# Row maxima spread by products with a repeated column, and a new order in the last pair of heads of a perceiver block

## The chip, the cores and the metric

The kernel runs on one core of a Trainium2 chip. Each core has five engines with their own queues: TensorE (PE), VectorE (DVE), ScalarE (ACT), GpSimd (POOL) and SyncE (SP, DMAs only). The metric is the time of one execution on the device, in microseconds (us).

## The reference

One block of a perceiver on 256 rows of 256 channels, in float32: a cross-attention over 4416 keys (4096 of a context, 64 of a prompt, 256 of the rows themselves), a causal self-attention with 16 heads, and a mixture of eight experts. All three have a residual and a layer norm ahead. The change is in the first part only:

```
q = layernorm(x) @ w_q                      # 8 heads of 64
ctx = [context, prompt @ w_prompt, layernorm(x) @ w_img]
k, v = ctx @ w_k, ctx @ w_v
attn = softmax(q k^T / 8)                   # 256 x 4416 for each head
x = x + (attn v) @ w_out + b_out
```

## The kernel before

The eight heads are worked in four **pairs** (0 to 3), the keys in nine **chunks** of 512 (the last has 320). A chunk is two **units** of two key tiles of 128, so a pair has 18 units; unit u of the program is 18 p + j. Queries stand on the free axis: scores of a unit fill one PSUM bank for each head of the pair, 128 keys by 2 x 256 queries.

The softmax needs the maximum of each query's row ahead of its exponentials. So one pair ahead TensorE computes "looks": products of the high parts of queries and keys with the queries on partitions (`looks`, L1224), and VectorE reduces each to one column (`look_max`, L877). When all chunks of the next pair are looked at, `pair_max` (L881) reduces them to m4, 128 queries by four columns (two heads, two halves of the queries). To subtract maxima from scores they must lie along the free axis and be the same on every partition: VectorE multiplies the identity with each column, four times, which gives four diagonal matrices (`diag`, L886), and TensorE multiplies a matrix of ones with them (`spread_max`, L1231). ScalarE copies the bank to `mb` (`mb_copy`, L643).

Then for each unit: TensorE's scores (`scores`, L1302, three products of high and low parts for each head and tile, which are 12 for a full unit), VectorE subtracts `mb` (`sub_unit`, L929) into one of five buffers `ering`, ScalarE takes the exponential in place (`exp_unit`, L683), TensorE multiplies with the values (`attend`, L1317) into the bank PV, and GpSimd adds the unit to `esum` (L555; `esum_odd` in pairs 1 and 3) for the denominators. Units in `DIRECT` (pairs 0 and 2) have the subtraction on TensorE instead. In the last pair some chunks' sums, `PE_QUADS`, are products with ones on TensorE into the bank DEN (L1330); what GpSimd adds is listed in `SUMMED`. At a pair's end `spread_den` (L1343) sums `esum` over the partitions, ScalarE copies the value sums out of PV (`sums_out`, L697), and VectorE divides in five steps during the next pair (`invert`, L942 and L949), or at once in the last (`den_copy` L935, `normalise_last`).

The order of every engine is written out in loops over p and g (chunk), with semaphores between the engines. In pairs 0 to 2 a step g also has the keys (L1214) and looks of the next pair, and from pair 1 chunk 2 on to pair 2 chunk 1 the values of the second half of the heads (L1203). Score banks are taken in turn from a ring of seven banks, of five in pair 3; `takes` says which release each bank waits for. A buffer of `ering` is free for unit u when unit u-5 is multiplied with the values and summed (`place_free`).

Of the kernel before, what the change touches and what calls it, by code (L numbers as in the profile page):

```python
# [15 lines left out]
F32 = mybir.dt.float32  # L16
# [52 lines left out]
PE_QUADS = (1, 3, 5, 7, 8)  # L69
# [49 lines left out]
def perceiver(nc, x, ctxT, promptT, w_prompt, w_img, w_q, w_k, w_v, w_out, b_out, wdT, ups, w_c,  # L119
              gate_w, base_wgu, base_wd, exp_wgu, exp_wd, rope, out):  # L120
    with ExitStack() as stack:
# [44 lines left out]
        onesr = at("onesr", [P, P], F32R)  # L166
# [14 lines left out]
        diag = at("diag", [P, 512], F32R)  # L181
# [5 lines left out]
        m4 = at("m4", [P, 2, 4], F32)  # L187
# [127 lines left out]
        dg_ready, mb_done, mb_ready = sem("dg_ready"), sem("mb_done"), sem("mb_ready")  # L315
# [59 lines left out]
        for p in range(PAIRS):  # L375
            if p + 1 == PAIRS:
                ring.remove(6)
            for g in range(NCH):
# [10 lines left out]
                if p and g == 2:  # L389
                    takes(("den", p - 1), den_kept, p)  # L390
                if ahead:
                    takes_looks(p + 1, next_chunk(g), 1)
                takes_scores(p * NU + 2 * g + 1)
        quads_free = last_use[6]
# [178 lines left out]
        def _(act):  # L573
# [155 lines left out]
            act.wait_ge(pv_done, PAIRS * JT)  # L729
            for m, src in ((mask4[:, :, :], mask[:, P:2 * P].rearrange("p (a k) -> p a k", a=1).broadcast_to([P, 4, P])),  # L730
# [83 lines left out]
        def _(dve):  # L814
# [60 lines left out]
            def look_max(p, c, k):  # L875
                dve.wait_ge(pr_done, looked(p, c, k) + 1)
                dve.tensor_reduce(mx[:, k, c:c + 1], bank_at["look", p, c, k][:, 0:keys_of(c)], AX_X, ALU.max).then_inc(pr_max, 1)  # L877

            def pair_max(p):
                dve.wait_ge(pr_max, 4 * NCH * (p + 1))  # L880
                link(dve.tensor_reduce(m4[:, p % 2, :], mx[:, :, :], AX_X, ALU.max))  # L881
                if p:
                    dve.wait_ge(mb_done, p)
                for i in range(4):
                    k = 2 * (i % 2) + i // 2
                    dve.tensor_scalar(diag[:, i * P:(i + 1) * P], ident[:, :], m4[:, p % 2, k:k + 1], None,  # L886
                                      ALU.mult).then_inc(dg_ready, 1)

            def up_projections():
# [8 lines left out]
                dve.tensor_copy(onesr[:, :], ones[:, :]).then_inc(gsel_ready, 1)  # L898
# [247 lines left out]
        def _(pe):  # L1146
            mm = pe.matmul

            def keep_busy(o, n):

                for i in range(n):
                    mm(o[:, 0:P], onesr[:, :], negr[:, :], start=True, stop=True)
# [74 lines left out]
            def spread_max(p):  # L1227

                ps = bank_free("spread", p)
                pe.wait_ge(dg_ready, 4 * (p + 1))  # L1230
                mm(ps[:, :], onesr[:, :], diag[:, :], start=True, stop=True).then_inc(mb_done, 1)  # L1231
# [89 lines left out]
            def attend_chunk(p, c):  # L1321
# [3 lines left out]
                if p == PAIRS - 1 and c in PE_QUADS:  # L1325
                    if c == PE_QUADS[0]:
                        pe.wait_ge(*quads_free)
                    for t in tiles_of(c):
                        r, g = rows_of(t), t % 4
                        ins = mm(DEN[32 * g:32 * g + 32, :], ones[0:r, 0:32], ering[(p * NU + t // 2) % RING][0:r, :, t % 2, :],  # L1330
                                 start=(c == PE_QUADS[0]), stop=(t + 4 >= JT))
# [17 lines left out]
            for p in range(PAIRS):  # L1349
                for g in range(NCH):  # L1350
# [10 lines left out]
                    if p and g == 2:  # L1361
                        spread_den(p - 1)
                    if u:
# [3 lines left out]
                    scores(u + 1)  # L1367
            attend_chunk(PAIRS - 1, NCH - 1)
# [239 lines left out]
```

## Time and profile before

Three runs took 462.95, 459.44 and 461.23 us, the median is 461.23.

| | |
|---|---|
| profiled execution, its own time | 459.42 us |
| its span, first to last instruction | 457.6 us |
| busy: PE, DVE, ACT, POOL | 431.8, 340.0, 251.5, 163.0 us |
| share of the chain that ended last | PE 86%, ACT 5%, DVE 5%, POOL 3% |
| granted TensorE clock, mean | 0.985 |

How to read it: a busy PE need not be at its peak, since products are pipelined and weight loads (PEld) run beside them. The granted clock is a share of full speed, 1.00 for 2.4 GHz and 0.50 for 1.2 GHz. In the page's 40 slices it is below 0.9 in two alone, the 11th (0.6) and the 22nd (0.8).

Columns of the views below. One line's instructions: line, engine, operation, names, count, then the duration in ns as least/median/most, the first and last start in us, and the forms. Timeline: start and length in us, engine, line, operation, out<-in, shapes, count, and in brackets how long the engine was idle before and who ended that. Chain: start, length, engine, tile, line. Windows: stretch and its length, then busy us (and instructions) of PE, PEld, DVE, ACT and POOL, the granted clock, the DMA engines' share and GB/s. Pair 0 runs from about 65 us, pair 1 from 118, pair 2 from 192 and pair 3 from 247 to 294 us.

### The profile page before, as it was taken

What the parts mean: (1) busy time and instruction counts of PE and PEld (TensorE: products, weight loads), DVE (VectorE), ACT (ScalarE), POOL (GpSimd) and SP (SyncE); (2) the same over time, 40 slices, a digit from 0 to 9 for tenths busy, and PEclk for the clock granted to TensorE, in tenths of its full rate; (3) what the DMA queues carried; (4) which work ended last, traced back from release to release, by engine and by line L of the source; (5) the groups of instructions that cost most, each with busy time, mean ns of one, the idle gap of its engine ahead of it and who ended that gap; (6) DMA issues with size and microseconds to landing.
All of it is one profiled execution on the core that took longest, in us unless ns stands there. A gap on an engine that the chain in (4) does not pass through costs nothing.

```text
span 457.6 us, 9067 instructions
## 1 busy us (share of the span) xinstructions
PE 431.8 (94%) x3552; PEld 348.2 (76%) x3552; DVE 340.0 (74%) x635; ACT 251.5 (55%) x511; POOL 163.0 (36%) x101
## 2 busy tenths in 40 slices
PE   3999989999799999999996889899999999999997
PEld 2787766666477878776663556388999999999997
DVE  4588648888667678868996466355867889998883
ACT  4575374444254545444443464527957795776651
POOL 2455006888265565447885455410000000000000
PEclk9999999999699999999998999999999999999999
DMA  8990000000000000010000000499000554660000
GB/s 230 250 286 3 0 1 1 1 1 1 2 1 0 1 2 1 0 47 2 1 1 0 1 1 1 147 308 363 5 1 1 196 196 147 222 217 5 1 1 24
DMA packets 18922, 30.64 MB, mean 67 GB/s; under 512 B 2432, under 2 KB 14208, under 8 KB 18880
## 3 DMA queue, kind: packets, MB, share of 16 engines
q1 hardware_dynamic: 18752, 29.79, 21.0%
q8 instruction: 29, 0.48, 0.5%
q0 software_dynamic: 128, 0.26, 0.2%
q14 instruction: 13, 0.11, 0.1%
HBM read 29.79 MB, written 0.26 MB: 66 GB/s over the span
## 4 chain that ended last, share of the span: by engine, by line
PE 86%; ACT 5%; DVE 5%; POOL 3%; issue 1%; DMA 1%; DVEq 0%; POOLq 0%; ACTq 0%
PE bank L1317 13%; PE bank L1214 10%; PE bank L1302 10%; PE bank L1203 8%; PE bank L1513 5%; PE bank L1518 5%; PE bank L1514 5%; PE bank L1224 4%; PE bank L1536 3%; PE bank L1535 3%; ACT ering L683 3%; PE bank L1538 2%; PE bank L1421 2%; POOL esum L555 2%; PE bank L1390 2%; DVE ering L929 1%
## 5 line engine op out<-in xcount | busy, mean ns | idle before, releaser
L929 DVE TENSOR_TENSOR ering<-bank,mb 128x512 f32<-128x512 f32 (+1 forms) x128 | 79.3, 666 | 33.4 <-PE bank L1302 31.2
L877 DVE TENSOR_REDUCE mx<-bank 128x1 f32<-128x512 f32 (+1 forms) x144 | 87.6, 659 | 21.5 <-PE bank L1224 21.3
L683 ACT ACTIVATE ering<-ering 128x512 f32<-128x512 f32 (+1 forms) x128 | 74.4, 614 | 35.3 <-DVE ering L929 35.2
L555 POOL TENSOR_TENSOR esum<-esum,ering 128x1024 f32<-128x1024 f32 (+1 forms) x32 | 74.4, 2324 | 15.3 <-ACT ering L683 12.8
L1317 PE MATMUL bank<-ering,v 128*64 128x256 f32 (+1 forms) x560 | 73.0, 398 | 4.7 <-ACT ering L683 2.8
L1302 PE MATMUL bank<-qh,ks 64*128 64x256 f32 (+1 forms) x560 | 65.6, 293 | 0.7 <-DVE ering L929 0.7
L555 POOL TENSOR_TENSOR esum_odd<-esum_odd,ering 128x1024 f32<-128x1024 f32 (+1 forms) x22 | 51.4, 2338 | 38.0 <-ACT ering L683 37.7
L635 ACT ACTIVATE ks<-bank 128x512 fp32r<-128x512 f32 (+1 forms) x36 | 20.9, 580 | 76.4 <-PE bank L1214 76.4
L1317 PEld LDWEIGHTS bank<-ering,v 128*64 128x64 f32 (+1 forms) x560 | 37.4, 139 | 31.9 <-ACT ering L683 10.5
L1302 PEld LDWEIGHTS bank<-qh,ks 64*128 64x128 f32 (+1 forms) x560 | 48.9, 188 | 12.0 <-issue 9.9
L1513 PE MATMUL bank<-xh,gu_l 128*128 128x256 f32 x180 | 47.2, 284 | 0.0
L1514 PE MATMUL bank<-xh,gu_h 128*128 128x256 f32 x180 | 47.1, 283 | 0.0
L1302 PE MATMUL bank<-ql,ks 64*128 64x256 f32 x280 | 40.1, 282 | 0.0
L1518 PE MATMUL bank<-xl,gu_h 128*128 128x256 f32 x180 | 36.4, 284 | 0.0
L1513 PEld LDWEIGHTS bank<-xh,gu_l 128*128 128x128 f32 x180 | 34.5, 192 | 0.1
L1514 PEld LDWEIGHTS bank<-xh,gu_h 128*128 128x128 f32 x180 | 34.5, 192 | 0.0
L873 DVE TENSOR_TENSOR ks<-bank,ks 128x512 fp32r<-128x512 f32 (+1 forms) x36 | 23.9, 665 | 14.0 <-ACT ks L635 13.7
L1224 PE MATMUL bank<-ks,qh 64*128 64x512 f32 (+1 forms) x144 | 30.9, 445 | 0.5 <-DVE ks L873 0.4
L787 ACT ACTIVATE hid_h<-hid 128x256 fp32r<-128x256 f32 (+1 forms) x54 | 22.3, 413 | 16.1 <-DVE hid L1086 11.1
L1535 PE MATMUL bank<-wd_h,hid_h 128*128 128x256 f32 x108 | 30.1, 283 | 0.0
L1536 PE MATMUL bank<-wd_l,hid_h 128*128 128x256 f32 x108 | 30.1, 283 | 0.0
L1007 DVE TENSOR_TENSOR gu_l<-wgu,gu_h 128x1024 fp32r<-128x1024 f32 (+1 forms) x18 | 26.8, 1491 | 2.2 <-ACT gu_h L725 1.4
(213 smaller groups left out, 956.2 us busy)
## 6 DMA issues: line engine op xcount, KB each, us to landing
wgu<-exp_wgu SPq DMA_DIRECT2D x8, 1408.0 KB, 6.3
wd<-exp_wd SPq DMA_DIRECT2D x8, 640.0 KB, 7.5
wdt_s<-wdT SPq DMA_DIRECT2D x3, 1024.0 KB, 11.5
raw<-ctxT SPq DMA_DIRECT2D x3, 512.0 KB, 9.1
wgu<-base_wgu SPq DMA_DIRECT2D x1, 1408.0 KB, 6.2
raw<-ctxT SPq DMA_DIRECT2D x5, 256.0 KB, 8.4
wd<-exp_wd SPq DMA_DIRECT2D x16, 64.0 KB, 7.4
wd<-base_wd SPq DMA_DIRECT2D x1, 640.0 KB, 7.5
```

What stands on the lines that cost most here:

```text
L555: pool.tensor_tensor(acc_e, acc_e, ering[n % RING][0:r, :, part, :], ALU.add).then_inc(summed, 1)
L683: act.activation(e, e, ACT.Exp, scale=XD ** -0.5).then_inc(e_ready, 1)
L877: dve.tensor_reduce(mx[:, k, c:c + 1], bank_at["look", p, c, k][:, 0:keys_of(c)], AX_X, ALU.max).then_inc(pr_max, 1)
L929: dve.tensor_tensor(ering[u % RING][0:r, h, 0:n, :], bank_at["scores", u, h][0:r, 0:n * T].rearrange("p (n t) -> p n t", n=n), top_of, ALU ...
L1214: ins = mm(ps[:, 0:w], s[:, cols], m[:, chunk], start=(t == 0), stop=(t == len(terms) - 1))
L1224: mm(to[h][:, 0:w], qh[head(h), p, qt * P:(qt + 1) * P], high[head(h)], start=True, stop=True).then_inc(pr_done, 1)
L1302: ins = mm(to[h][0:r, t * T:(t + 1) * T], k[head(h)], q[head(h), p, :], start=(i == 0 and u not in DIRECT), stop=(i == 2))
L1317: ins = mm(PV[64 * h:64 * h + 64, 0:T], v[0:r, jt, d0:d0 + XD], ering[u % RING][0:r, h, t, :], start=(jt == 0), stop=(jt == JT - 1))
L1513: mm(o, parts[ct][1], xh[:, ct, :], start=(ct == 0), stop=False)
L1514: mm(o, parts[ct][0], xh[:, ct, :], start=False, stop=False)
L1518: ins = mm(o, parts[ct][0], xl[:, ct, :], start=False, stop=(ct == CC - 1))
L1535: mm(o, hh, wh, start=(i == 0), stop=False)
```

## The change

Three things. The maxima are spread by four products whose first operand is one column of m4, repeated 128 times, and whose second is the identity (`eyer`); the diagonal matrices and the tile of ones go, and m4 is written as float32r. In the last pair both units of a chunk are scored before the value products of the chunk before (but for the first chunk), and the denominators of pair 2 are summed one unit later. In the last pair three chunks (2, 5, 8) have their sums on TensorE instead of five (1, 3, 5, 7, 8). ScalarE waits for the last sum ahead of its masks, which lie where a buffer of `ering` was.

```diff
--- before.py
+++ after.py
@@ -66,7 +66,7 @@
 LOOK_ORDER = [(c, k) for c in (NCH - 1, *range(NCH - 1)) for k in range(4)]
 
 NU = 2 * NCH
-PE_QUADS = (1, 3, 5, 7, 8)
+PE_QUADS = (2, 5, 8)
 SUMMED = [p * NU + j for p in range(PAIRS) for j in range(NU) if p + 1 < PAIRS or j // 2 not in PE_QUADS]
 
 DIRECT = {p * NU + 2 * g for p in (0, 2) for g in (1, 3, 5, 7)}
@@ -163,7 +163,7 @@
         ident = at("ident", [P, P], F32)
         mask = at("mask", [P, 2 * P], F32)
         ones = at("ones", [P, P], F32)
-        onesr = at("onesr", [P, P], F32R)
+        eyer = at("eyer", [P, P], F32R)
         negr = at("negr", [P, P], F32R)
         gsel = at("gsel", [P, XD], F32)
         RING = 5
@@ -178,13 +178,12 @@
         rden = at("rden", [P, T], F32)
         diag_at = base + top[0]
         esum = [at("esum", [P, 2, 2, T], F32), esum_odd]
-        diag = at("diag", [P, 512], F32R)
         ot_at = base + top[0]
         ot = at("ot", [P, PAIRS, T], F32)
         xs = at("xs", [P, TT, C], F32)
         bb = at("bb", [P, C], F32)
         mx = at("mx", [P, 4, NCH], F32)
-        m4 = at("m4", [P, 2, 4], F32)
+        m4 = at("m4", [P, 2, 4], F32R)
         st = at("st", [P, TT, 6], F32)
         ag = at("ag", [P, TT, 2], F32)
         sd = at("sd", [P, TT], F32)
@@ -312,7 +311,7 @@
         kp_done, khi, klo = sem("kp_done"), sem("khi"), sem("klo")
         den_kept = sem("den_kept")
         pr_done, pr_max = sem("pr_done"), sem("pr_max")
-        dg_ready, mb_done, mb_ready = sem("dg_ready"), sem("mb_done"), sem("mb_ready")
+        top_ready, mb_done, mb_ready = sem("top_ready"), sem("mb_done"), sem("mb_ready")
         st_done, mid_ready, e_ready, pv_done = sem("st_done"), sem("mid_ready"), sem("e_ready"), sem("pv_done")
         rden_ready = sem("rden_ready")
         summed = sem("summed")
@@ -386,11 +385,13 @@
                     takes_looks(p + 1, next_chunk(g), 0)
                 if p and g == 0:
                     takes(("spread", p), mb_ready, p + 1)
-                if p and g == 2:
+                if ahead and p and g == 2:
                     takes(("den", p - 1), den_kept, p)
                 if ahead:
                     takes_looks(p + 1, next_chunk(g), 1)
                 takes_scores(p * NU + 2 * g + 1)
+                if not ahead and g == 2:
+                    takes(("den", p - 1), den_kept, p)
         quads_free = last_use[6]
 
         def hi_lo(p, lo, hi):
@@ -727,6 +728,7 @@
 
             load_table(ACT.Sqrt)
             act.wait_ge(pv_done, PAIRS * JT)
+            act.wait_ge(summed, len(SUMMED))
             for m, src in ((mask4[:, :, :], mask[:, P:2 * P].rearrange("p (a k) -> p a k", a=1).broadcast_to([P, 4, P])),
                            (mask2[:, :, :], mask[:, :].rearrange("p (a k) -> p a k", a=1).broadcast_to([P, 2, 2 * P])),
                            (identr[:, :], ident[:, :])):
@@ -873,18 +875,14 @@
                 dve.tensor_tensor(low, bank_at["keys", p, c][:, 0:w], high.bitcast(F32), ALU.subtract).then_inc(klo, 1)
 
             def look_max(p, c, k):
+                if p and c == NCH - 1:
+                    dve.wait_ge(top_ready, p)
                 dve.wait_ge(pr_done, looked(p, c, k) + 1)
                 dve.tensor_reduce(mx[:, k, c:c + 1], bank_at["look", p, c, k][:, 0:keys_of(c)], AX_X, ALU.max).then_inc(pr_max, 1)
 
             def pair_max(p):
                 dve.wait_ge(pr_max, 4 * NCH * (p + 1))
-                link(dve.tensor_reduce(m4[:, p % 2, :], mx[:, :, :], AX_X, ALU.max))
-                if p:
-                    dve.wait_ge(mb_done, p)
-                for i in range(4):
-                    k = 2 * (i % 2) + i // 2
-                    dve.tensor_scalar(diag[:, i * P:(i + 1) * P], ident[:, :], m4[:, p % 2, k:k + 1], None,
-                                      ALU.mult).then_inc(dg_ready, 1)
+                dve.tensor_reduce(m4[:, p % 2, :], mx[:, :, :], AX_X, ALU.max).then_inc(top_ready, 1)
 
             def up_projections():
 
@@ -895,7 +893,7 @@
                         dst = bd[:, :, 16:24].rearrange("p h (m two) -> p h m two", two=2)
                         src = bd[:, :, 8:16].rearrange("p h (m two) -> p h m two", two=2)
                         dve.tensor_copy(dst[:, :, :, k], src[:, :, :, 1 - k]).then_inc(bd_ready, 1)
-                dve.tensor_copy(onesr[:, :], ones[:, :]).then_inc(gsel_ready, 1)
+                dve.tensor_copy(eyer[:, :], ident[:, :]).then_inc(gsel_ready, 1)
                 dve.tensor_scalar(negr[:, :], ones[:, :], -1.0 / XD, None, ALU.mult).then_inc(gsel_ready, 1)
 
             for c in range(NCH):
@@ -1149,7 +1147,7 @@
             def keep_busy(o, n):
 
                 for i in range(n):
-                    mm(o[:, 0:P], onesr[:, :], negr[:, :], start=True, stop=True)
+                    mm(o[:, 0:P], eyer[:, :], negr[:, :], start=True, stop=True)
 
             def transposed(n, xn):
 
@@ -1227,8 +1225,11 @@
             def spread_max(p):
 
                 ps = bank_free("spread", p)
-                pe.wait_ge(dg_ready, 4 * (p + 1))
-                mm(ps[:, :], onesr[:, :], diag[:, :], start=True, stop=True).then_inc(mb_done, 1)
+                pe.wait_ge(top_ready, p + 1)
+                for i in range(4):
+                    k = 2 * (i % 2) + i // 2
+                    ins = mm(ps[:, i * P:(i + 1) * P], m4[:, p % 2, k:k + 1].broadcast_to([P, P]), eyer[:, :], start=True, stop=True)
+                ins.then_inc(mb_done, 1)
 
             def fold(i):
 
@@ -1328,7 +1329,7 @@
                     for t in tiles_of(c):
                         r, g = rows_of(t), t % 4
                         ins = mm(DEN[32 * g:32 * g + 32, :], ones[0:r, 0:32], ering[(p * NU + t // 2) % RING][0:r, :, t % 2, :],
-                                 start=(c == PE_QUADS[0]), stop=(t + 4 >= JT))
+                                 start=(c == PE_QUADS[0]), stop=(t == max(i for q in PE_QUADS for i in tiles_of(q) if i % 4 == g)))
                     ins.then_inc(quad_done, 1)
 
             def spread_den(p):
@@ -1358,13 +1359,17 @@
                         looks(p + 1, next_chunk(g), 0)
                     if p and g == 0:
                         spread_max(p)
-                    if p and g == 2:
+                    if ahead and p and g == 2:
                         spread_den(p - 1)
-                    if u:
+                    if u and (ahead or g == 0):
                         attend_chunk(*before(p, g))
                     if ahead:
                         looks(p + 1, next_chunk(g), 1)
                     scores(u + 1)
+                    if g == 2 and not ahead:
+                        spread_den(p - 1)
+                    if g and not ahead:
+                        attend_chunk(*before(p, g))
             attend_chunk(PAIRS - 1, NCH - 1)
             spread_den(PAIRS - 1)
```

VectorE where pair 0 ends (`ks_54` and `ks` are keys of the next pair, `m_92` and `m_91` the maxima m4, `mx` the looks' maxima). Before:

```order
L877 TENSOR_REDUCE mx<-bank 128x1 x4
L929 TENSOR_TENSOR ering_78<-bank,mb 64x256 x2
L881 TENSOR_REDUCE m_92<-mx 128x4
L886 TENSOR_SCALAR diag<-ident,m_92 128x128 x4
L873 TENSOR_TENSOR ks_54<-bank,ks_54 128x320
L877 TENSOR_REDUCE mx<-bank 128x1 x2
L929 TENSOR_TENSOR ering_79<-bank,mb 128x512 x2
L877 TENSOR_REDUCE mx<-bank 128x1 x2
```

and now:

```order
L881 TENSOR_REDUCE mx<-bank 128x1 x4
L927 TENSOR_TENSOR ering_78<-bank,mb 64x256 x2
L885 TENSOR_REDUCE m_91<-mx 128x4
L875 TENSOR_TENSOR ks_54<-bank,ks_54 128x320
L881 TENSOR_REDUCE mx<-bank 128x1 x2
L927 TENSOR_TENSOR ering_79<-bank,mb 128x512 x2
L881 TENSOR_REDUCE mx<-bank 128x1 x2
```

The four diagonal products are gone between the maxima and the keys of the next pair.

TensorE at the start of pair 3, from the last value product of pair 2 (`ering_79`) to pair 3's first ones (`ering_58`, `ering_76`); `qh,ks` and `ql,ks` are scores, 12 products in a unit. Before:

```order
L1317 MATMUL bank<-ering_79,v 64x256 x2
L1302 MATMUL bank<-qh,ks 128x256 x2
L1302 MATMUL bank<-ql,ks 128x256 x2
L1302 MATMUL bank<-qh,ks 128x256 x4
L1302 MATMUL bank<-ql,ks 128x256 x2
L1302 MATMUL bank<-qh,ks 128x256 x4
L1302 MATMUL bank<-ql,ks 128x256 x2
L1302 MATMUL bank<-qh,ks 128x256 x4
L1302 MATMUL bank<-ql,ks 128x256 x2
L1302 MATMUL bank<-qh,ks 128x256 x2
L1317 MATMUL bank<-ering_58,v 64x256 x4
L1317 MATMUL bank<-ering_76,v 64x256 x4
```

and now, from the fifth row of scores behind the same value product:

```order
L1303 MATMUL bank<-ql,ks 128x256 x2
L1303 MATMUL bank<-qh,ks 128x256 x4
L1303 MATMUL bank<-ql,ks 128x256 x2
L1303 MATMUL bank<-qh,ks 128x256 x4
L1303 MATMUL bank<-ql,ks 128x256 x2
L1303 MATMUL bank<-qh,ks 128x256 x4
L1303 MATMUL bank<-ql,ks 128x256 x2
L1303 MATMUL bank<-qh,ks 128x256 x4
L1303 MATMUL bank<-ql,ks 128x256 x2
L1303 MATMUL bank<-qh,ks 128x256 x2
L1318 MATMUL bank<-ering_58,v 64x256 x4
L1318 MATMUL bank<-ering_76,v 64x256 x4
```

Nine rows of scores, which are two units or 24 products, stand between the value products before; now it is thirteen rows, three units or 36 products (the first four of them stand ahead of the rows shown). From there on each later step has one unit's lead more.

GpSimd in pair 3, from its first sum to its memsets (`ering0` to `ering4` are the five buffers). Before:

```order
L551 TENSOR_TENSOR esum_odd_57<-ering4_58,ering0_76 128x1024
L555 TENSOR_TENSOR esum_odd_57<-esum_odd_57,ering3_79 128x1024
L555 TENSOR_TENSOR esum_odd_57<-esum_odd_57,ering4_58 128x1024
L555 TENSOR_TENSOR esum_odd_57<-esum_odd_57,ering2_78 128x1024
L555 TENSOR_TENSOR esum_odd_57<-esum_odd_57,ering3_79 128x1024
L555 TENSOR_TENSOR esum_odd_57<-esum_odd_57,ering1_77 128x1024
L555 TENSOR_TENSOR esum_odd_57<-esum_odd_57,ering2_78 128x1024
L558 MEMSET v2_123 128x2x16
```

and now:

```order
L552 TENSOR_TENSOR esum_odd_57<-ering4_58,ering0_76 128x1024
L556 TENSOR_TENSOR esum_odd_57<-esum_odd_57,ering1_77 128x1024
L556 TENSOR_TENSOR esum_odd_57<-esum_odd_57,ering2_78 128x1024
L556 TENSOR_TENSOR esum_odd_57<-esum_odd_57,ering0_76 128x1024
L556 TENSOR_TENSOR esum_odd_57<-esum_odd_57,ering1_77 128x1024
L556 TENSOR_TENSOR esum_odd_57<-esum_odd_57,ering2_78 128x1024
L556 TENSOR_TENSOR esum_odd_57<-esum_odd_57,ering3_79 128x1024
L556 TENSOR_TENSOR esum_odd_57<-esum_odd_57,ering1_77 128x1024
L556 TENSOR_TENSOR esum_odd_57<-esum_odd_57,ering2_78 128x1024
L556 TENSOR_TENSOR esum_odd_57<-esum_odd_57,ering3_79 128x1024
L556 TENSOR_TENSOR esum_odd_57<-esum_odd_57,ering4_58 128x1024
L559 MEMSET v2_122 128x2x16
```

Four sums more: seven rows become eleven.

## Rows read from the trace of the kernel before

**Rows 1.** One line's instructions: VectorE's diagonal products (L886) and last product (L949).

```profile
L886 DVE TENSOR_SCALAR diag<-ident,m x16: 274/281/1369, 58.2 to 246.5; 128x128 fp32r<-128x128 f32 x16
...
L949 DVE TENSOR_TENSOR ot<-pvs,rden x3: 424/425/1716, 171.3 to 278.6; 128x256 f32<-128x256 f32 x3
```

**Rows 2.** Timeline: pair 0 to 1, pair 1 to 2, and twelve filler products later.

```profile
114.98 0.17 DVE L881 TENSOR_REDUCE m<-mx 128x4 f32<-128x36 f32 x1
...
115.19 2.59 DVE L886 TENSOR_SCALAR diag<-ident,m 128x128 fp32r<-128x128 f32 x4
...
117.93 0.76 PE L1231 MATMUL bank<-diag,onesr 128*128 128x512 f32 x1 [2.65 <-DVE diag L886]
...
191.19 0.19 PEld L1231 LDWEIGHTS bank<-diag,onesr 128*128 128x128 f32 x1 [0.17 <-DVE ks L873]
...
299.29 1.64 PE L1152 MATMUL bank<-negr,onesr 128*128 128x128 f32 x12
```

**Rows 3.** The chain that ended last, at the same two places.

```profile
113.74 2.38 POOL esum L555
...
116.11 1.68 DVE diag L886 x3
...
123.50 2.44 PE bank L1214 x5
...
194.77 1.35 PE bank L1214 x5
```

**Rows 4.** Windows, all engines, with TensorE's granted clock.

```profile
118.00:122.00 4.00, 4.00 (x15) 1.67 (x17) 2.27 (x5) 1.82 (x3) 0.00 (x0) 0.50 0.00 0
...
247.00:250.50 3.50, 3.50 (x15) 1.17 (x15) 1.29 (x2) 1.82 (x3) 0.00 (x0) 0.51 0.00 0
...
250.50:254.00 3.50, 1.71 (x28) 1.53 (x27) 2.41 (x4) 1.69 (x4) 0.33 (x1) 1.00 0.00 0
```

**Rows 5.** Timeline, pair 2 to 3.

```profile
244.01 0.17 DVE L881 TENSOR_REDUCE m<-mx 128x4 f32<-128x36 f32 x1
...
246.93 0.66 PE L1231 MATMUL bank<-diag,onesr 128*128 128x512 f32 x1 [3.58 <-DVE diag L886]
...
247.53 3.02 PE L1317 MATMUL bank<-ering,v 128*64 128x256 f32 x12
...
253.96 1.95 PE L1317 MATMUL bank<-ering,v 128*64 128x256 f32 x16 [1.79 <-ACT pvs L697]
...
255.84 0.39 PE L1302 MATMUL bank<-qh,ks 64*128 64x256 f32 x2
```

**Rows 6.** Timeline, two steps of pair 3.

```profile
270.42 0.39 PE L1302 MATMUL bank<-qh,ks 64*128 64x256 f32 x2
...
271.54 2.48 DVE L929 TENSOR_TENSOR ering<-bank,mb 128x512 f32<-128x512 f32 x4 [2.19 <-PE bank L1302]
...
272.05 1.08 PE L1317 MATMUL bank<-ering,v 128*64 128x256 f32 x8
...
273.54 1.08 PE L1317 MATMUL bank<-ering,v 128*64 128x256 f32 x8 [0.41 <-ACT ering L683]
...
273.57 2.39 POOL L555 TENSOR_TENSOR esum_odd<-esum_odd,ering 128x1024 f32<-128x1024 f32 x1 [1.55 <-ACT ering L683]
...
274.56 0.39 PE L1302 MATMUL bank<-qh,ks 64*128 64x256 f32 x2
...
278.04 0.54 DVE L942 RECIPROCAL rden<-den 128x64 f32<-128x64 f32 x1
...
279.65 0.39 PE L1302 MATMUL bank<-qh,ks 64*128 64x256 f32 x2
```

**Rows 7.** Timeline, the end of pair 3.

```profile
290.84 0.65 PE L1317 MATMUL bank<-ering,v 64*64 64x256 f32 x4 [0.37 <-ACT ering L683]
...
291.42 2.02 PE L1330 MATMUL bank<-ering,ones 128*32 128x512 f32 x6
...
293.48 0.69 DVE L935 COPY den<-bank 128x512 f32<-128x512 f32 x1 [3.15 <-PE bank L1330]
```

## The prediction

> **What bounds the kernel now.** I read the page's slices first: TensorE is busy nearly throughout, so only a stretch where it waits, or an instruction that it loses, can move the end. Then the waits and the chain, for the stretches where it does wait (67 to 292 us, the attention over nine chunks of keys for four pairs of heads), and last the timeline of three of them: the steps from pair 0 to 1, from pair 2 to 3, and pair 3.
>
> *Pair 0 to 1.* VectorE has the maxima at 115.15 us, then spends 2.59 us on four diagonal products, and TensorE, which has nothing else to do in its order, starts the spreading product at 117.93 after 2.65 us of idleness [rows 2]. One such product takes 0.28 us alone but 1.37 at worst [rows 1], and the chain passes from a GpSimd sum, 113.74 to 116.12, to the diagonal products [rows 3]: they stand behind a sum on GpSimd. From then on TensorE works at half its clock: granted 0.50 (1.2 GHz) in 118 to 122 us [rows 4]. The next chunk's key products take 2.44 us; behind the step from pair 1 to 2 they take 1.35 [rows 3].
>
> *Pair 2 to 3* repeats it: maxima at 244.18, spreading at 246.93 after 3.58 us idle, clock 0.51 until 250.5 [rows 4, 5]. *Pair 1 to 2* does not: value projections for the next half fill TensorE, and its spreading product waits 0.17 us at most [rows 2].
>
> *Pair 3* has no look-ahead work. A step of one chunk is 24 score products (270.42 to 272.05, 1.63 us), eight value products, a wait of 0.41 us for ScalarE's exponentials, eight more: 4.14 us from 270.42 to 274.56, and 5.09 with the eight sums of ones, 274.56 to 279.65 [rows 6]. VectorE subtracts four halves in 2.48 us of it, GpSimd adds one unit in 2.39 [rows 6]. TensorE waits because the chunk's second unit (2g+1), whose exponentials the second half needs, was scored only one unit earlier.
>
> **The change, part by part.** A difference of under 1% (4.6 us) can't be told from none here.
>
> (a) *Diagonal products gone, pair 0 to 1.* The maxima are ready at 115.15 instead of a diagonal at 117.78; TensorE has just ended its look products, so the spread starts at 115.3: 2.6 us. The four new products of 128 columns: twelve of that width and type take 1.64 us elsewhere, so four take 0.55, against 0.76 for the old one [rows 2]: nothing. A first operand with a repeated column is in no row; at the least it costs what a full one does, at the most I let it cost as much again as the whole product, 0.5 us each time; I take 0, since the load is the same 128 by 128. From the spread to the next key products it was 5.57 us (117.93 to 123.50); the same stretch at full clock is 3.58 (191.19 to 194.77) [rows 2, 3]. With TensorE never idle over 0.3 us I let the clock stay, which gives 2.0, and 1.1 more in the key products (2.44 against 1.35). Their chain goes on through the copy, the exponentials and the first value product of pair 1, none of which is on TensorE's clock. Behind that, TensorE's order decides again. Sum 5.7.
>
> (b) *Pair 0 start:* the spread stands behind folds, and its copy behind ScalarE's copies of weights: 0. *Pair 1 to 2:* 0.1.
>
> (c) *Pair 2 to 3.* Spread at 244.3 instead of 246.93: 2.6. The twelve value products behind it took 3.02 us at half clock [rows 5]; sixteen take 1.88 at full (253.96 to 255.84) [rows 5], so twelve take 1.4, 1.6 saved. Then ScalarE decides: spread, copy of the maxima, subtractions, exponentials of unit 1, and the copy out of the value sums, for which pair 3's first value product waits. I follow these: copy of the maxima from 245.0, subtractions of unit 0 from 245.65; TensorE scores unit 1 from 246.4 to 247.2, its exponentials end 249.4, the copy 249.8, the first value product starts at 249.9 instead of 253.96: 4.0 in all. TensorE is idle for 1.0 us at 243.35, and again near 249; a gap of 1.79 at 252 did not lower the clock [rows 4, 5].
>
> (d) *Pair 3, order.* In (d) and (e) both kernels' first value product of pair 3 is set to 253.96. The scores of both units now stand ahead of the value products. At the first step the scores of unit 3 move into that wait for the copy: 0.81 (half of 1.63). Afterwards the exponentials that a value product needs have a whole step of lead: subtractions start 1.1 us into a step (271.54); the wait shows the first unit's exponentials ready 2.0 us later (273.54), the second's follow 1.24 behind, 1.78 with the reciprocal that now stands between them (0.54): ready at 4.9 us; needed at 3.51 + 1.63 + 0.94 = 6.1 [rows 6]. A step becomes 1.63 + 1.88 = 3.51 instead of 4.14: 0.62 for each of six. In the last one the wait of 0.37 before the last value tile goes, with its restart 0.5 [rows 7]. Banks: unit u's scores take those of u-2 and u-3, subtracted 0.8 us before; the ring of five exponentials is released by value products one step earlier. Both hold. Sum 0.8 + 3.7 + 0.5 = 5.0.
>
> (e) *Sums of ones on three chunks instead of five:* two blocks of eight products, each the difference of the two steps, 0.99 with rounding: 2.0. What they did goes to GpSimd: four more sums of 2.39, eleven in all. Behind chunks 1, 4 and 7 it is late, since two chunks bring 9.6 us in 7.0 us, but every third chunk is free and three steps last 11.5. Last four: first unit ready at 274.8, done at 284.4. TensorE's own last sums start at 284.35 (7.05 before 291.4) and the closing product follows VectorE's copy, which came 2.06 after their start, 293.48 [rows 7], and lasts 0.7: 287.1. GpSimd has 2.7 us to spare, so I cost it at nothing; ScalarE's new wait for it, before the masks, is covered by its table load.
>
> Sum: 5.7 + 0.1 + 4.0 + 5.0 + 2.0 = **16.8 us**. The profiled execution took 459.42, so 442.6; the median shown is 1.8 higher, and I forecast **443.5**.
>
> **Two rules of the Trainium skill.** The trace has VectorE's product of two SBUF tiles (ot) at 0.42 us, and at 1.72 where it begins at 171.3 beside a GpSimd sum [rows 1]. With more sums in pair 3 it may meet one: ready at 274.65, the sum at 274.8; a loss is bounded by 0 and 1.3 us, and I take 0 because GpSimd idles then. The Trainium skill, "SBUF — State Buffer", Who interferes with whom, says that the one that starts first keeps the shared pair for its whole instruction and that a DVE instruction with two SBUF inputs contends with one of GpSimd that reads SBUF; both rows agree, and by it GpSimd would be what waits.
>
> The clock fell after 2.65 us idle at one place and 3.6 at the other, and stayed at a gap of 1.79; it stayed low through the key products that end at 125.94 at the one, 8 us, and until 250.5 at the other, 3.5 [rows 3, 4]. So where it falls is not the gap's length alone. The Trainium skill, "TensorE: Matmul & The Clock Gate", What's actually happening, says that the monitor's window runs freely and does not start with the kernel; by it, in other executions the fall lies elsewhere or is missing, which speaks against part of my gain. That is the first rival.
>
> **The rivals.**
> 1. *The clock falls all the same at the boundaries (or was not low in the median run of before).* For: TensorE still idles 1.0 us and again 1.0 in pair 2 to 3, and works thinly around it. Against: the gap of 1.79. Then 3.1 and about 1.5 of (a) and (c) are missing: 446 to 448. Chance 0.22.
> 2. *Pair 3 isn't set by TensorE's order:* a copy, bank or exponential holds each step at 4.1. For: VectorE's reciprocal now stands between the subtractions; against: 1.2 us of slack. Gain of (d) shrinks to about 1.3: 447.2. Chance 0.14.
> 3. *The spread doesn't get cheaper:* a repeated column is read so slowly, 1.2 us more for each of four, that the 9.7 us of (a) and (c) are lost; with 2 the result is within 1%, 457. Nothing in the rows shows such loads. Chance 0.04.
> 4. *Slower: GpSimd becomes the bound of pair 3.* Its last four sums have 12.4 us until the closing product, so from 3.1 us each (2.39 now) they decide, and through the ring they then hold VectorE's subtractions and TensorE. To end over 1% late, eleven sums from about 244 (the start of pair 3, 9.8 earlier) must last beyond 299, the old 294.3 of the closing product plus 4.6: 5.0 each; the result is then 464 or more. Only sums that are locked out by VectorE each time could do that, and the subtractions, which run beside them today, don't. Chance 0.03.
>
> My forecast has 0.57: 443.5, on its own 440 to 446.5. With rivals 1 and 2 the range is **440 to 450** (both together give 451). Faster by over 1%: 0.93; within: 0.04; slower: 0.03.
>
> **What would show it.** (a), (c): the spreading products start within 0.5 us of the maxima; clock 1.00 in the 10 us behind each; the first value product of pair 3 comes 5.6 us after its spread instead of 7.0. (d): steps of 3.5 us in pair 3, no wait of value products for exponentials after the first. (e): two steps of 4.5, GpSimd's last sum over 2 us before VectorE's copy of the sums. Wrong, if the clock shows 0.5 at a boundary, if steps are above 3.8, or if a closing product waits for GpSimd.

## The result, and the profile after

The changed kernel takes **443.82 us** (four runs, 443.33 to 444.39); the kernel before, run in between on the same chip, 460.68 (459.44 to 462.95). The ratio is 0.963, with a 95% interval of 0.959 to 0.967: 16.9 us less. The forecast was 443.5, with 440 to 450 as its range.

The head of the page of the changed kernel: span, busy time, slices.

```profile
span 441.4 us, 9061 instructions
...
PE 423.5 (96%) x3548; PEld 347.0 (79%) x3548; DVE 331.5 (75%) x619; ACT 251.2 (57%) x511; POOL 172.5 (39%) x105
...
PEclk9999999999999999999999999999999999999999
```

The profiled execution took 443.40 us, its span is 16.2 us shorter, and the two slices of 0.6 and 0.8 in the clock's row of before are gone. GpSimd is busy 9.5 us more, its four new sums.

The timeline of the changed kernel at the step from pair 0 to 1 and from pair 2 to 3 (columns: start, duration, engine, line, operation, output and inputs, count, idle time ahead of it and its releaser):

```profile
115.19 0.17 DVE L885 TENSOR_REDUCE m<-mx 128x4 fp32r<-128x36 f32 x1
...
115.51 0.63 PE L1231 MATMUL bank<-eyer,m 128*128 128x128 f32 x4
116.07 1.66 PE L1318 MATMUL bank<-ering,v 128*64 128x256 f32 x12
...
122.67 0.65 PE L1318 MATMUL bank<-ering,v 128*64 128x256 f32 x4 [0.90 <-ACT pvs L698]
...
238.82 0.17 DVE L885 TENSOR_REDUCE m<-mx 128x4 fp32r<-128x36 f32 x1
239.14 0.63 PE L1231 MATMUL bank<-eyer,m 128*128 128x128 f32 x4 [0.97 <-DVE m L885]
239.70 1.66 PE L1318 MATMUL bank<-ering,v 128*64 128x256 f32 x12
...
244.27 0.36 ACT L698 ACTIVATE pvs<-bank 128x256 f32<-128x256 f32 x1
...
244.78 0.87 PE L1318 MATMUL bank<-ering,v 128*64 128x256 f32 x6 [1.06 <-ACT pvs L698]
```

The four products with the repeated column take 0.63 us together and start 0.15 us behind the end of the maxima (115.36 and 238.99) at both places. The twelve value products behind them take 1.66 us, where before they took 3.02 [rows 5]. Pair 3's first value product comes 5.64 us after the spread (before 7.03). The chain of waits in between (columns: start, duration, what, count):

```profile
239.77 1.59 PE bank L1318 x12
...
241.37 0.96 PE bank L1303 x12
...
242.41 0.70 DVE ering L927
...
243.14 0.62 ACT ering L684
...
244.27 0.37 ACT pvs L698
```

Windows of the changed kernel, from both places on (columns: window, its length, busy time and instructions of PE, PEld, DVE, ACT and POOL, granted clock, DMA share, GB/s):

```profile
116.00:122.00 6.00, 5.60 (x47) 3.48 (x45) 4.74 (x10) 3.21 (x6) 1.58 (x2) 1.00 0.01 3
...
238.00:244.00 6.00, 4.74 (x56) 3.42 (x52) 3.87 (x9) 3.44 (x7) 3.20 (x2) 1.00 0.01 3
...
244.00:250.00 6.00, 5.22 (x56) 3.96 (x58) 4.32 (x8) 4.26 (x10) 5.22 (x3) 1.00 0.00 0
```

TensorE's granted clock is 1.00 (2.4 GHz) where before it was 0.50 [rows 4].

**Pair 3.** In the chain of waits its steps begin at 251.10, 255.59, 259.09, 262.59, 267.10 and 270.59: 3.50 us each, 4.50 where sums of ones are in them. From the first value product to the closing sums it is 30.42 us (244.78 to 275.20), before 37.46. GpSimd's sums and the end of pair 3 in the changed kernel's timeline:

```profile
256.63 1.29 DVE L927 TENSOR_TENSOR ering<-bank,mb 128x512 f32<-128x512 f32 x2 [1.60 <-POOL esum_odd L556]
...
265.42 0.43 DVE L947 TENSOR_TENSOR ot<-pvs,rden 128x256 f32<-128x256 f32 x1
265.67 9.98 POOL L556 TENSOR_TENSOR esum_odd<-esum_odd,ering 128x1024 f32<-128x1024 f32 x4 [1.49 <-ACT ering L684]
...
268.14 2.48 DVE L927 TENSOR_TENSOR ering<-bank,mb 128x512 f32<-128x512 f32 x4 [1.09 <-POOL esum_odd L556]
...
275.20 2.02 PE L1331 MATMUL bank<-ering,ones 128*32 128x512 f32 x6
...
277.27 0.69 DVE L933 COPY den<-bank 128x512 f32<-128x512 f32 x1 [3.72 <-PE bank L1331]
...
278.11 1.08 PE L1344 MATMUL bank<-esum_odd,ones 128*64 128x256 f32 x8 [0.88 <-DVE den L933]
```

GpSimd is done at 275.65, 2.46 us ahead of the closing product, which waits for VectorE's copy. VectorE, not TensorE, waits twice for a buffer that GpSimd still reads. Both of these subtractions begin 1.11 us behind the first scores of their step (255.52 and 267.03 in the timeline), as they do in a step where they wait for the scores (260.10, step from 259.02: 1.08), so the two waits delay nothing.

### The profile page after: what moved, and what is told of

It reads as the page before. It is cut to its first block, busy times and chain, and to the rows that moved or that the text cites. A ratio compares the mean times of both kernels' runs of the same rounds, so it can differ in the third digit from the quotient of the medians.

```text
span 441.4 us, 9061 instructions
## 1 busy us (share of the span) xinstructions
PE 423.5 (96%) x3548; PEld 347.0 (79%) x3548; DVE 331.5 (75%) x619; ACT 251.2 (57%) x511; POOL 172.5 (39%) x105
## 4 chain that ended last, share of the span: by engine, by line
PE 90%; DVE 4%; ACT 3%; issue 1%; DMA 1%; POOL 1%; DVEq 0%; POOLq 0%; ACTq 0%
PE bank L1318 14%; PE bank L1303 11%; PE bank L1212 10%; PE bank L1201 8%; PE bank L1518 5%; PE bank L1523 5%; PE bank L1519 5%; PE bank L1222 5%; PE bank L1541 3%; PE bank L1540 3%; PE bank L1543 2%; PE bank L1426 2%; PE bank L1395 2%; PE bank L1168 1%; PE bank L1445 1%
## 5 line engine op out<-in xcount | busy, mean ns | idle before, releaser
L556 POOL TENSOR_TENSOR esum_odd<-esum_odd,ering 128x1024 f32<-128x1024 f32 (+1 forms) x26 | 61.0, 2345 | 28.0 <-ACT ering L684 26.6
L1318 PE MATMUL bank<-ering,v 128*64 128x256 f32 (+1 forms) x560 | 68.8, 386 | 2.0 <-ACT pvs L698 2.0
L1303 PE MATMUL bank<-qh,ks 64*128 64x256 f32 (+1 forms) x560 | 64.2, 289 | 0.9 <-DVE ering L927 0.8
L1303 PEld LDWEIGHTS bank<-qh,ks 64*128 64x128 f32 (+1 forms) x560 | 48.0, 184 | 10.4 <-issue 7.9
```

The source lines that it names most:

```text
L556: pool.tensor_tensor(acc_e, acc_e, ering[n % RING][0:r, :, part, :], ALU.add).then_inc(summed, 1)
L1303: ins = mm(to[h][0:r, t * T:(t + 1) * T], k[head(h)], q[head(h), p, :], start=(i == 0 and u not in DIRECT), stop=(i == 2))
L1318: ins = mm(PV[64 * h:64 * h + 64, 0:T], v[0:r, jt, d0:d0 + XD], ering[u % RING][0:r, h, t, :], start=(jt == 0), stop=(jt == JT - 1))
```

## The experiments

Each kernel's runs alternate with runs of the kernel before, or stand beside them on one chip. Which granted clock the kernel before had moves its own time: its 13 runs beside e1 to e4 took 458.9 us at 0.988, 459.5 to 459.6 at 0.985, 460.1 to 460.4 at 0.981, and 462.3 to 463.4 at 0.977 and 0.978; on other chips it took 459.0 at 0.988, 460.2 and 461.1 at 0.981, and 462.2 to 463.3 at 0.977 and 0.978. The changed kernel always had 1.00. So a ratio to before holds this too, and where it matters I compare at equal clock, among runs beside each other.

**The parts apart.** Theory: the gains add up, (a) to (c) from the spread, (d) from the order, (e) from the sums. Rival: one part carries the others.

*e1_spread_only*: the changed kernel with the old order of pair 3, and

```
-PE_QUADS = (2, 5, 8)
+PE_QUADS = (1, 3, 5, 7, 8)
```

> The changed kernel with the old order of pair 3 and the old five chunks of sums of ones: only the spread of the maxima is new. Theory (three independent parts; this one is wait plus clock): faster than before by 5.5 at pair 0 to 1 and 4.0 at pair 2 to 3, 9.5 us together, so about 451; the granted clock is 1.00 throughout; steps of pair 3 stay at 4.1 and 5.1 us. Rival (the clock falls by the free-running window, not because of this wait): 5 us, about 455.5, with 0.5 somewhere in the clock row. Rival (the parts are worth something only together): under 5 us.

451.28 us (451.02 to 451.46), ratio 0.977 (0.972 to 0.983), clock 1.00. Its span is 8.2 us shorter, and its first pair began 1.1 later than in the trace of before, which has nothing to do with the edit: 9.3. From it to the changed kernel it is another 7.5 by the medians, and 7.03 in the stretch from pair 3's first value product to the closing sums (37.45 us in e1's trace, 245.76 to 283.21; forecast 7.0). Behind the spread its timeline reads:

```profile
240.12 0.63 PE L1229 MATMUL bank<-eyer,m 128*128 128x128 f32 x4 [0.96 <-DVE m L883]
...
245.76 1.95 PE L1316 MATMUL bank<-ering,v 128*64 128x256 f32 x16 [1.78 <-ACT pvs L696]
```

The first value product comes at the same distance, 5.64, as in the changed kernel; what the new order gives the first step is score products in that wait of 1.78 us.

*e2_order_only*: before, with the new order of pair 3 in both engines' programs.

```
-                    if u:
+                    if u and (ahead or g == 0):
                         attend_chunk(*before(p, g))
...
                     scores(u + 1)
+                    if g and not ahead:
+                        attend_chunk(*before(p, g))
```

> The kernel before, with only the new order of pair 3 (both units' scores ahead of the value products, the denominators of pair 2 one unit later); diagonal products and five chunks of sums of ones stay. Theory: 5.0 us faster, about 455.7; steps of 3.5 and 4.5 us, no wait of value products for exponentials; first value product of pair 3 to the last sums of ones 32.4 us instead of 37.5. Rival (the order gains only with GpSimd's new load or the early boundary): under 2 us.

455.57 us (455.19 to 455.88), ratio 0.986 (0.981 to 0.992), all runs at a clock of 0.981: 4.7 less than before's runs at that clock. Its steps are of 3.5 and 4.5 us, and from pair 3's first value product to the closing sums it is 32.64 us (255.14 to 287.78; expected 32.4, before 37.46). The chain of waits of e2, in pair 3 (columns: start, duration, what, count):

```profile
251.06 4.14 PE bank L1304 x36
255.20 2.05 PE bank L1319 x16
```

The 36 scores ahead of the first value product run at half clock here (4.14 us; 2.35 in e8, below), so part of the first step's gain goes to the clock.

*e3_quads_only*: before, with chunks 2, 5 and 8 summed on TensorE (and the closing flag of each group of rows, and ScalarE's wait for the sums, to fit).

```
-PE_QUADS = (1, 3, 5, 7, 8)
+PE_QUADS = (2, 5, 8)
```

> The kernel before, with only the new set of chunks whose sums are on TensorE (2, 5, 8 instead of 1, 3, 5, 7, 8); order and diagonal products stay. Theory: two blocks of eight products go, 2.0 us faster, about 458.7; GpSimd has eleven sums in a pair of steps of 4.1 us and ends over 3 us ahead of the closing product. Rival (four more sums on GpSimd hold VectorE's buffers): no gain, steps behind chunks 3, 4, 6, 7 above 4.2 us.

A median of 461.04 over ten runs (458.40 to 461.51) against 460.36 for before, ratio 0.998 (0.994 to 1.001): nothing to be seen. Sorted by clock it is otherwise: three runs at 0.981 take 458.40 to 458.48 where before takes 460.1 to 460.4, so 1.9 us less; seven at 0.978 take 460.6 to 461.5 where before takes 462.9 to 463.4. Windows of e3:

```profile
246.00:248.00 2.00, 0.40 (x1) 0.29 (x1) 1.46 (x3) 0.00 (x0) 1.17 (x1) 0.50 0.00 0
...
252.00:254.00 2.00, 2.00 (x22) 1.89 (x18) 0.97 (x2) 0.24 (x1) 0.00 (x0) 0.50 0.03 8
254.00:256.00 2.00, 0.78 (x6) 0.47 (x6) 1.60 (x3) 2.00 (x5) 0.88 (x1) 0.50 0.00 0
256.00:258.00 2.00, 2.00 (x13) 1.21 (x11) 0.00 (x0) 0.29 (x1) 1.86 (x2) 0.50 0.00 0
```

Up to pair 3 e3's TensorE has the same instructions as before's, and idles the same time ahead of the spread (3.57 us, before 3.58); yet the clock is at half from 246 to 258 us, in the trace of before only until 250.5 [rows 4]. The gains, 9.3 for e1 (by the spans, before's at 0.985) and 4.7 and 1.9 for e2 and e3 (by runs at equal clock), are 15.9 together, against 16.2 us between the spans of before and after: within some tenths of a us the parts add.

**Is the clock's fall made by the idleness?** *e4_fillers*: before, with filler products ahead of the wait for the diagonal ones.

```
                 ps = bank_free("spread", p)
+                keep_busy(ps, {1: 17, 3: 24}.get(p, 0))
                 pe.wait_ge(dg_ready, 4 * (p + 1))
```

> The kernel before, with 17 and 24 products of 128 columns, into the bank that the spread then overwrites, while TensorE waits for the diagonal matrices of pairs 1 and 3: the wait stays, its idleness goes. Theory (idleness lowered the clock, and half clock cost 3.1 and 1.5 us): clock 1.00 behind both boundaries, 4 to 4.6 us faster, about 456.3; the spread starts where it did. Rival (clock falls for another reason, or lies off the path): clock 0.5 again or no change in time.

454.81 us (454.71 to 456.00), ratio 0.986 (0.980 to 0.991), clock 1.00. The diagonal products are as late as before, but its timeline has full speed behind them:

```profile
243.93 0.50 PE L1232 MATMUL bank<-diag,onesr 128*128 128x512 f32 x1 [0.69 <-DVE diag L886]
244.36 1.66 PE L1318 MATMUL bank<-ering,v 128*64 128x256 f32 x12
...
249.44 0.87 PE L1318 MATMUL bank<-ering,v 128*64 128x256 f32 x6 [1.79 <-ACT pvs L697]
```

So it is the idle TensorE that lowers the clock: 4.5 us by the spans, 5.5 by the medians (expected 4 to 4.6), over a quarter of the whole gain, can be had without touching the maxima.

**Is the lock with GpSimd what made the diagonal products late?** *e5_no_last_sums*: before, without GpSimd's sums of the last chunk of pairs 0 to 2. It leaves these keys out of the denominators, so its result is not the reference's.

```
-... if p + 1 < PAIRS or j // 2 not in PE_QUADS]
+... if (j // 2 < NCH - 1 if p + 1 < PAIRS else j // 2 not in PE_QUADS)]
```

> The kernel before without GpSimd's sums of the last chunk of keys in pairs 0, 1 and 2 (they are left out of the denominators, to which 1 is added), so that nothing runs on GpSimd while VectorE makes the diagonal products. Theory (the products stand behind GpSimd's sums): all sixteen take 0.28 us, four 1.1 instead of 2.6; the spread of pair 1 starts 1.3 us after the maxima, so 1.4 us earlier, that of pair 3 as well; 2.9 us faster, and up to 4.6 more if the shorter idleness (1.2 and 2.1 us) no longer lowers the clock. Rival (the products are slow for what they read or write): 2.6 us again, no change.

455.97 us (two runs, 455.72 and 456.22; before 460.18), ratio 0.989 (0.978 to 1.001), so not certain by itself, and 3.1 less than the one run of before there at the same clock (459.03 at 0.988). From the maxima of pair 0 to the end its trace is 4.5 us shorter (454.4 - 116.27 against 457.6 - 114.98). The steps from pair 0 to 1 and from pair 2 to 3 in e5's timeline:

```profile
116.27 0.17 DVE L883 TENSOR_REDUCE m<-mx 128x4 f32<-128x36 f32 x1
...
116.48 0.87 DVE L888 TENSOR_SCALAR diag<-ident,m 128x128 fp32r<-128x128 f32 x4
...
117.50 0.47 PE L1233 MATMUL bank<-diag,onesr 128*128 128x512 f32 x1 [0.92 <-DVE diag L888]
...
241.72 0.47 PE L1233 MATMUL bank<-diag,onesr 128*128 128x512 f32 x1 [1.88 <-DVE diag L888]
242.11 2.98 PE L1319 MATMUL bank<-ering,v 128*64 128x256 f32 x12
```

The same four diagonal products take 0.87 us without a sum beside them, 2.59 with one [rows 2]: of the 2.78 us between maxima and spread (1.06 here) 1.7 came from the sum beside them, the lock. The clock stays at 1.00 behind the 0.92 us of idleness, but falls behind the 1.88 at the second place (0.50 in 244 to 252 us). e1 idles 1.78 ahead of a value product without a fall, so a gap of this size decides nothing by itself.

**How near is GpSimd?** *e6_quads_8*: the changed kernel with TensorE's sums of ones on one chunk. Chunk 8 has three tiles of keys and the bank DEN four groups of rows, so this kernel leaves the fourth group unwritten and its denominators are not the reference's; the other engines' work is as described.

```
-PE_QUADS = (2, 5, 8)
+PE_QUADS = (8,)
```

> The changed kernel with only chunk 8's sums on TensorE: GpSimd has fifteen sums in pair 3. Theory: they follow each other without a gap at 2.5 us from 244.5 and end at 282.1; the closing product waits for them, 282.2 instead of 278.1, while TensorE has two blocks less; 4 us slower than the changed kernel, about 448, and value products wait for exponentials again because VectorE waits for free buffers. Rival (a sum alone costs 2.39, the first merges two, GpSimd keeps up): 2 us faster than the changed kernel.

449.70 us (449.36 and 450.04), 5.9 more than the changed kernel (4 expected). End of pair 3 in e6's timeline:

```profile
247.09 35.10 POOL L556 TENSOR_TENSOR esum_odd<-esum_odd,ering 128x1024 f32<-128x1024 f32 x14
...
277.19 2.36 PE L1331 MATMUL bank<-ering,ones 128*32 128x512 f32 x6
...
282.25 1.97 PE L1344 MATMUL bank<-esum_odd,ones 128*64 128x256 f32 x8 [2.71 <-POOL esum_odd L556]
```

Fourteen sums stand back to back until 282.2, 2.5 us from one start to the next, and VectorE's last subtractions wait for their buffers. The closing product comes 4.14 us later than in the changed kernel, and since TensorE idled 2.71 us, it and the output projection run at half clock: to the next stage it takes 7.66 us (282.25 to 289.91) instead of 4.96, 2.7 more. This is rival 4's mechanism, reached by more sums and not by slower ones.

*e7_quads_48*: the same with two chunks.

```
-PE_QUADS = (2, 5, 8)
+PE_QUADS = (4, 8)
```

> The changed kernel with the sums of two chunks (4, 8) on TensorE instead of three: GpSimd has thirteen sums in pair 3. It has needed 2.5 us for one where several follow each other. Theory (TensorE loses eight products, 1.0 us, but GpSimd's sums, back to back from the first at 244.5, end at 277.0 and then decide): closing product at 277.1 instead of 278.1, at best 1.0 us faster; between -1.0 and +0.5. Rival (GpSimd has room for two more): 1.0 us faster with time to spare.

443.78 us (443.42 to 444.59); the changed kernel, run again in the same job as *after_again*, 444.03. One block of eight products less on TensorE, about 1.0 us, brought 0.25, which is less than the runs scatter. The number is in the range expected, the mechanism is not: GpSimd's sums ended at 277.5, ahead of the closing product (278.31), which waited for VectorE's copy. e7's timeline shows who took the 1.0 us:

```profile
262.57 7.44 POOL L556 TENSOR_TENSOR esum_odd<-esum_odd,ering 128x1024 f32<-128x1024 f32 x3
...
265.79 1.98 DVE L947 TENSOR_TENSOR ot<-pvs,rden 128x256 f32<-128x256 f32 x1
...
269.69 1.08 PE L1318 MATMUL bank<-ering,v 128*64 128x256 f32 x8 [0.58 <-ACT ering L684]
```

Here the product ot meets a running sum and takes 1.98 us instead of 0.43; the exponentials behind it are late, the value products wait 0.58, and this step lasts 4.31 us instead of 3.50.

**What the profile after left.** *after_again*: the changed kernel itself, beside e7 and what follows.

> The changed kernel once more, as the measure for the three beside it. Theory: 443.8 as before, granted clock 1.00 in all runs and a spread of about 1 us, while the runs of the kernel before spread over 4 us with clocks of 0.977 to 0.988.

444.03 us (443.62 to 444.16), clock 1.00 in each run; ratio 0.961 (0.958 to 0.963), since before took 462.19 there.

*e8_pvs_early*: in pairs 1 to 3 ScalarE copies the value sums of the pair before one place earlier in its program: behind the exponentials of the new pair's first unit, ahead of those of its second.

```
-                    if g == 1 and p:
-                        sums_out(p - 1)
                     ...
                     exp_unit(u)
+                    if g == 0 and p:
+                        sums_out(p - 1)
```

> The changed kernel with ScalarE's copy of the value sums of a pair one place earlier in its order, behind the exponentials of the next pair's first unit instead of its second's. Theory (the wait of 0.9 us in pair 1 and 1.1 in pair 3 of the first value product is for that copy): 1.7 us faster, between 1.0 and 2.0. Rival (the exponentials of the same units are as late): under 0.5.

441.91 us (441.32 to 442.89), 2.1 less (1.0 to 2.0 expected). In its trace the stretch from the maxima to the new pair's first value product is 6.52 us in pair 1 and 4.82 in pair 3, where the changed kernel has 7.48 and 5.96: 1.0 and 1.1 less. The chain of waits of e8 in pair 3 goes from scores to value products without a gap:

```profile
240.50 2.35 PE bank L1303 x36
242.85 1.88 PE bank L1318 x16
```

*e9_three*: e8, with the maxima of the next pair taken ahead of the last unit's subtraction, and the closing sum in a bank of its own, so that its first eight products need not wait for VectorE's copy.

```
                         look_max(p + 1, next_chunk(g), 3)
+                        if g == NCH - 1:
+                            pair_max(p + 1)
                     sub_unit(u + 1)
-                if p + 1 < PAIRS:
-                    pair_max(p + 1)
...
-                if last:
-                    pe.wait_ge(den_out, 1)
-                ps = DEN if last else bank_free("den", p)
+                ps = bank[4] if last else bank_free("den", p)
...
                 if last:
+                    pe.wait_ge(den_out, 1)
```

> The changed kernel with the early copy, the reduction of the next pair's maxima ahead of the subtraction of a pair's last unit, and the closing sum of pair 3 in another bank, so that its first eight products need not wait for VectorE's copy of the sums. Theory: 1.7 for the copy, 0.7 for the 0.97 us that TensorE idles ahead of the spread of pair 3, 0.9 for the closing products: 3.3 us faster, about 440.5. Rival for the last: GpSimd's last sum (275.65) now decides, gain 0.9 less.

**440.45 us** (439.63 to 440.85), ratio 0.953 (0.950 to 0.955), 3.6 less than the changed kernel beside it. The spread in e9's timeline waits 0.44 us instead of 0.97, and the closing sums start before the copy:

```profile
238.66 0.63 PE L1231 MATMUL bank<-eyer,m 128*128 128x128 f32 x4 [0.44 <-DVE m L885]
...
275.54 1.08 PE L1342 MATMUL bank<-esum_odd,ones 128*64 128x256 f32 x8
275.64 0.69 DVE L933 COPY den<-bank 128x512 f32<-128x512 f32 x1 [3.72 <-PE bank L1331]
```

## Why the prediction was right

By its own steps, in the two traces:

| step | forecast | measured | from |
|---|---|---|---|
| (a) pair 0 to 1 | 5.7 | 5.56 | start of the maxima to first value product of pair 1: 7.48 (115.19 to 122.67), before 13.04 (114.98 to 128.02) |
| (b) pair 1 to 2 | 0.1 | -0.2 | from there to the maxima of pair 3: 116.15, before 115.99 |
| (c) pair 2 to 3 | 4.0 | 3.99 | maxima to first value product of pair 3: 5.96, before 9.95 |
| (d) and (e), pair 3 | 7.0 | 7.04 | 30.42, before 37.46 |
| the rest | 0 | -0.2 | the maxima of (a) come 0.21 later; closing sums to the end 166.2 in both |
| sum | 16.8 | 16.2 | the spans |

(a) The spread comes 2.63 us earlier (forecast 2.6), from it to the next key products it takes 1.86 less (2.0), from there to the value product 1.07 less (1.1). The four products cost 0.63 us against the 0.55 that I took from the fillers. Rival 3 is out: a repeated column costs at most these 0.08 us for four products, where the rival needed 1.2 for each. Nor need it be that much: e4's fillers, whose first operand is a full one, take 2.12 us for 17 and 2.90 for 24 in its timeline, 0.11 for each further product, by which four would take 0.67.

(c) The stretch that I followed took 5.64 us against 5.6. The chain in the trace goes through the spread, the twelve value products, the scores of unit 1, their subtraction and exponentials, and the copy of the sums; the copy of the maxima is not in it. So the faster value products are on the path: 1.36 us (3.02 against 1.66), nearly all that the stretch lost (7.03 to 5.64). I had put them at 1.6. e8 shows the last member: moving that copy alone makes the stretch 1.1 us shorter.

(d) and (e) The slack of 1.2 us for the exponentials held, and rival 2 is out: steps of 3.50 and 4.50, and e2 alone gives 4.7 of 5.0. The half clock in its first step may be the difference; 0.3 us is too little to be shown here. e3 gives 1.9 of 2.0. The banks leave more room than I said: the ring has six banks in pair 3, not five, and from unit 9 on a unit's scores take those of the unit three before. Sums that follow each other begin 2.50 us apart, not 2.39, so the last four took 9.98 us instead of 9.6; the closing product too came 0.2 later than I had it (2.91 us behind the start of TensorE's last sums, not 2.76), and GpSimd's spare time was 2.46 instead of 2.7. I had called two chunks' sums "late" without asking who waits; it is VectorE, and there, as seen above, the wait delays nothing.

**Of the rivals**, the first was half right. Its mechanism is real: e4 and e5 show the fall to come from idleness, e3 shows that the same gap is followed by 3.5 us of half clock in one execution and over 10 in another, and the runs of the kernel before spread over 4 us with their clock. It lost because the changed kernel's gaps of 0.97 and 1.06 us never brought a fall in any of its eight runs. That it would not fall was judged from a single gap of 1.79 us; e5, where the clock fell behind one of 1.88, shows how little that row could carry, and the 0.22 for the rival was not too much; to that extent the forecast was lucky. The Trainium skill, "TensorE: Matmul & The Clock Gate", What's actually happening, lets the monitor's window run free of the kernel. The differing lengths in the traces of before and e3 agree with it. The other half of this rival, that before's clock might not be low in its median run, is out: each of its runs whose clock was recorded has 0.977 to 0.988.

The fourth rival names the nearest limit. The forecast put the point at 3.1 us a sum; e6 reached it the other way, by 15 sums instead of 11. e7 reached the lock that I had bounded by 1.3 us and taken as 0: the changed kernel escapes it because ot starts at 265.42 and the sum at 265.67, 0.25 us apart. I had argued that from 274.65 against 274.8. By the rule of the Trainium skill, "SBUF — State Buffer", Who interferes with whom, the first to start keeps the shared port and the other waits. The traces agree for VectorE: here ot came first and took 0.43 us, in e7 the sum did and ot took 1.98. That GpSimd waits is not seen: no sum of these in the changed kernel's trace lasts over 2.43 us (median 2.39). Right, then, but by a margin of 0.25 us, and e7's edit used it up.

What is open: what makes the low clock last 3.5 us in one place and over 10 in another. It was not tried.

## What to carry to other kernels

Cost a wait of TensorE at its length and then look at the clock behind it: here 6.2 us of waiting brought another 4.5 us in matrix products at half speed, and products without use in the gap got those back. Where an instruction is slow only in places, look for a partner on another engine whose instructions it meets there, and compare the two starts in the timeline: here it was a lock, and in e7 it moved to another instruction when the sums moved. And read a comparison by the granted clock before calling a small edit worthless: e3's 1.9 us vanish in a median.

## What the runs showed of the hardware

- A first operand of the product with a repeated column (one column read 128 times) loads no slower than a full one: a load took 0.19 us, as full ones of 128 columns do, and four products with 128 columns 0.63 us.
- VectorE beside a GpSimd sum: four diagonal products 2.59 us (before), alone 0.87 (e5); the product of two tiles 1.98 (e7), alone 0.43 (after). A sum on GpSimd lasts 2.39 us; sums that follow each other begin 2.50 us apart.
- TensorE's granted clock fell to 0.50 behind 1.88 (e5), 2.65 and 3.58 (before) and 2.71 us of idleness (e6), not behind 0.97 and 1.06 (after), 1.78 (e1) and 1.79 (before, e4), and stayed low from 3.5 us (before) to over 10 (e3).
